# Causal mask carried in spare rows of the second transposed-score product

**Profiler page.** The page is one execution under the profiler, slowest core; times in us unless marked ns, Lnnn a source line. Parts: engine busy times, 40 slices in busy tenths (PEclk is TensorE's granted clock), DMA queues, the critical chain, the costliest instruction groups (busy, mean ns, idle before and its releaser), DMA issues.

```text
span 396.7 us, 14408 instructions
## 1 busy us (share of the span) xinstructions
PE 366.2 (92%) x4734; PEld 266.3 (67%) x4734; DVE 355.3 (90%) x1305; ACT 296.9 (75%) x566; POOL 232.2 (59%) x204
## 2 busy tenths in 40 slices
PE   6566899999999999999999999999899986999994
PEld 2223577777777777777877778778699943566663
DVE  5878889999999999999999999999987789899996
ACT  1676988899888898899988989899864363455551
POOL 8105577767677677767777677774660023455553
PEclk9889999999999999999999999999999989899998
DMA  8499543455334543455334543455000000000003
GB/s 195 87 219 230 141 90 81 90 120 114 80 80 104 118 96 80 87 111 118 81 80 101 117 100 80 86 117 147 10 3 2 3 0 2 0 0 0 0 0 107
DMA packets 42477, 32.51 MB, mean 82 GB/s; under 512 B 10033, under 2 KB 41937, under 8 KB 42449
## 3 DMA queue, kind: packets, MB, share of 16 engines
q1 hardware_dynamic: 42448, 32.14, 36.8%
HBM read 5.85 MB, written 1.05 MB: 17 GB/s over the span
## 4 chain that ended last, share of the span: by engine, by line
PE 72%; DVE 15%; issue 7%; ACT 3%; DMA 1%; SPq 1%; DVEq 1%; ACTq 0%
PE bank L968 10%; PE bank L969 10%; PE bank L970 10%; PE bank L1073 7%; PE bank L1059 7%; PE bank L1060 7%; PE bank L1087 4%; PE bank L1089 4%; PE bank L1088 4%; PE bank L1127 4%; PE bank L1061 3%; DVE arena L770 3%; DVE arena L946 2%; DVE arena L786 1%; DVE arena L778 1%
## 5 line engine op out<-in xcount | busy, mean ns | idle before, releaser
L424 POOL TENSOR_TENSOR arena<-arena 128x512 f16<-128x512 f32 x152 | 179.7, 1192 | 79.3 <-ACT arena L531 68.8
L968 PE MATMUL bank<-arena 128*128 (+3 forms) x528 | 119.3, 260 | 12.1 <-DVE arena L936 5.1
L969 PE MATMUL bank<-arena 128*128 (+3 forms) x528 | 120.7, 261 | 0.0
L770 DVE CUSTOM_DVE_ANT_0 arena<-bank,arena 128x128 bf16<-128x128 f32 (+3 forms) x256 | 117.5, 487 | 2.4 <-issue 2.1
L970 PE MATMUL bank<-arena 128*128 (+3 forms) x528 | 118.4, 260 | 0.0
L524 ACT ACTIVATE arena<-bank 128x512 f32<-128x512 f32 x160 | 95.4, 597 | 19.8 <-PE bank L1061 18.7
L531 ACT ACTIVATE arena<-arena 128x512 f16<-128x512 f32 x128 | 81.3, 635 | 0.0
L1059 PE MATMUL bank<-arena 128*128 128x128 f16 (+3 forms) x256 | 76.7, 299 | 0.7 <-ACT arena L524 0.6
L1060 PE MATMUL bank<-arena 128*128 128x128 f16 (+3 forms) x256 | 73.3, 299 | 0.0
L968 PEld LDWEIGHTS bank<-arena 128*128 128x128 f16 (+1 forms) x528 | 51.9, 99 | 31.6 <-DVE arena L786 7.0
L441 POOL TENSOR_TENSOR arena<-arena 128x512 f16<-128x512 f32 x32 | 37.1, 1159 | 56.6 <-ACT arena L624 49.8
(11 more groups left out here) (97 smaller groups left out, 585.6 us busy)
## 6 DMA issues: line engine op xcount, KB each, us to landing
arena<-arena SPq DMA_DIRECT2D x64, 192.0 KB, 2.8
arena<-arena SPq DMA_DIRECT2D x64, 128.0 KB, 2.4
arena<-arena SPq DMA_DIRECT2D x64, 64.0 KB, 2.4
arena<-in_L_attn_x_dram SPq DMA_DIRECT2D x4, 256.0 KB, 4.0
arena<-in_L_ffn_up_proj_dram SPq DMA_DIRECT2D x2, 512.0 KB, 5.4
out_dram<-arena SPq DMA_DIRECT2D x4, 256.0 KB, 2.3
arena<-in_L_attn_Q_w_dram SPq DMA_DIRECT2D x1, 512.0 KB, 5.2
arena<-in_L_attn_K_w_dram SPq DMA_DIRECT2D x1, 512.0 KB, 4.5
```

The lines of the kernel that those rows point to most:

```text
L424: g.tensor_tensor(Pl[:, n[1] % 2, u, :], P32[:, (5 * n[1] + u) % 4, :], Ph[:, n[1] % 2, u, :], ALU.subtract).then_inc(pl_done, 1)
L770: v.tensor_tensor_reduce(junk[:, idx % 2, first:first + n], sn_b[idx % 2][:, first:first + n], mask[:, S - n:S], -1.0 / SC, 3e38, ALU.add, ...
L968: pe.matmul(dst, ah, bh, start=first, stop=False)
L969: pe.matmul(dst, ah, bl, start=False, stop=False)
```

**Old kernel.**

| what | value |
|---|---|
| time, median of 3 runs | 398.93 us (398.37 to 399.13) |
| the profiled execution's own time | 398.56 us |
| its span | 396.7 us |
| TensorE products busy | 366.2 us (92%), 4734 instructions |
| TensorE weight loads busy | 266.3 us (67%) |
| VectorE busy | 355.3 us (90%) |
| ScalarE busy | 296.9 us (75%) |
| GpSimd busy | 232.2 us (59%) |
| mean granted TensorE clock | 0.979 |
| DMA, moved in all | 32.51 MB |

**Reference program.**

```python
q = einsum('bpm,hmd->bphd', x, Q_w) + Q_b      # x is layer-normed; k and v likewise
logits = einsum('bqhd,bkhd->bhqk', q, k) / sqrt(64)
logits = where(triu(ones((s, s)), k=1), -100000.0, logits)
attn = einsum('bhqk,bkhd->bqhd', softmax(logits), v)
x = x + einsum('bqhd,hdm->bqm', attn, O_w) + O_b
# then: x = x + sum over experts of gate * (silu(h1) * h2) @ down, top 2 of 8
```

**Modification.** The constant rows of the second product now carry part of the mask. `stair` and `hot` are patterns of 64 rows made once by GpSimd: row r of KLO is -65504 for the keys beyond query r - 1, row r of QSH is 65504 at query r - 1 of each tile of 128, for 63 queries. Four DMAs spread them over the four rings and two heads of `stack`, 256 KB each. The second product is cut into its diagonal block of 128 columns, over all 128 partitions, and the rest, over 65 partitions; the mask product runs between them and covers the last 65 queries of the block. For the last key tile there is no rest. The memsets of the two regions of `stack` fall away, and two waits on the new semaphore are added.

```diff
-        An = f32(cut(S), QT, P)
+        an_at = cut(S)
+        An = f32(an_at, QT, P)
+
+
+        MROWS = DH - 1
+        BIG = 65504.0
+        stair, hot = (f16(an_at + i * S // 2, QT, P) for i in range(2))
...
+                    if number(m) == 0:
+                        sp.wait_ge(rows_in, 64)
...
             sp.wait_ge(const_done, 3)
+            for kind, pattern in ((KLO, stair), (QSH, hot)):
+                for h in range(2):
+                    sp.dma_start(stack[DH:P, :, kind, h, :], pattern[DH:P].rearrange("p a b -> p (a b)").unsqueeze(1)
+                                 .broadcast_to([DH, 4, S])).then_inc(rows_in, 16)
             pipeline(sp, step, prepare)
...
-            for kind in (KLO, QSH):
-                g.memset(arena[DH:P, stack_at:stack_at + 8 * 2 * S].rearrange("p (r k n) -> p r k n", r=4, k=4)[:, :, kind, :],
-                         0.0).then_inc(ident_done, 1)
+            for pattern in (stair, hot):
+                g.memset(pattern[DH:P], 0.0).then_inc(ident_done, 1)
             pool.wait_ge(ident_done, 8)
-            for h in range(2):
-                g.memset(stack[DH:DH + 1, :, KLO, h, :], SC).then_inc(ident_done, 1)
+            g.affine_select(out=stair[DH:P], in_=stair[DH:P], compare_op=ALU.is_ge, fill=-BIG, base=-1,
+                            pattern=[[0, QT], [-1, P]], channel_multiplier=1).then_inc(ident_done, 1)
+            g.affine_select(out=hot[DH:P], in_=hot[DH:P], compare_op=ALU.not_equal, fill=BIG, base=-1,
+                            pattern=[[0, QT], [-1, P]], channel_multiplier=1).then_inc(ident_done, 1)
             pool.wait_ge(ident_done, 10)
-            g.memset(dummy[:, 1:2], 0.0).then_inc(const_done, 1)
+            g.memset(stair[DH:DH + 1], SC).then_inc(const_done, 1)
             pool.wait_ge(const_done, 3)
...
             def scores_t(m, u):
                 idx, r = 5 * m[1] + u, m[1] % 4
+                if number(m) == 0 and u == 0:
+                    pe.wait_ge(rows_in, 64)
                 if u == 0:
                     pe.wait_ge(shift_in[m[1] % 2], halfcount(m, 16, 16))
                 wait(pe, exp_done, count(m, 5, u - 1))
@@ -1057,8 +1072,11 @@
                     dst = st_b[idx % 2][:, first:first + S - P * j]
                     st = stack[:, r, :, h]
                     pe.matmul(dst, st[:, KHI, keys], st[:, QHL, rows], start=True, stop=False)
-                    pe.matmul(dst, st[:, KLO, keys], st[:, QSH, rows], start=False, stop=False)
-                    mm = pe.matmul(st_b[idx % 2][:, first:first + P], identb, mask_t, start=False, stop=True)
+                    pe.matmul(dst[:, 0:P], st[:, KLO, keys], st[:, QSH, keys], start=False, stop=False)
+                    mm = pe.matmul(dst[:, MROWS:P], identb, mask_t[:, MROWS:P], start=False, stop=(j == QT - 1))
+                    if j < QT - 1:
+                        mm = pe.matmul(dst[:, P:], st[0:DH + 1, KLO, keys], st[0:DH + 1, QSH, P * (j + 1):S],
+                                       start=False, stop=True)
                 mm.then_inc(st_mm, 1)
```

More of the change, by code:

```diff
@@ L170, in build @@
         ident_done, const_done = sem("ident_done"), sem("const_done")
+        rows_in = sem("rows_in")
         stat_done, ln_done = sem("stat_done"), sem("ln_done")
```

**Forecast.** The prediction took TensorE to bound the kernel where the change acts: 398.9 - 6.1 (6.7 removed, 0.6 added) + 0.4 for the first steps + 1.0 for VectorE = 394.2, given as 394.3 us, range 392.6 to 398.6.

**After the run.** The edit saved 0.59% of the run time.

| what | before | after |
|---|---|---|
| time, median (lowest to highest), 6 runs each | 398.75 us (398.37 to 399.35) | 395.97 us (394.88 to 397.35) |
| the profiled execution, its span | 398.56 us, 396.7 us | 394.88 us, 393.1 us |
| TensorE products busy | 366.2 us, 4734 | 359.3 us, 4926 |
| VectorE, ScalarE, GpSimd busy | 355.3, 296.9, 232.2 us | 351.3, 295.8, 226.9 us |
| mean granted TensorE clock | 0.979 | 0.987 |

The ratio of the times is 0.9941, 95% interval 0.9924 to 0.9958: 2.8 us faster by the medians. The profiled execution after is the fastest of its six.

What follows compares the result with a forecast made beforehand.

Steps and rivals of the forecast that it cites:

- TensorE bounds the kernel here, so its time removed should mostly leave the end: Steady stage: TensorE is busy 39.93 of 40 us, so TensorE time removed there should mostly shorten the kernel; net 6.1 us.
- The mask product, 26 ns less for each of 256, 6.7 us: TensorE's mask products: narrowing from 128 to 65 columns saves about 26 ns on each of 256, 6.7 us removed.
- The cut of the second product in two, 3 ns for each of 192 more products, 0.6 us: Second product, split for three of four key tiles: 192 more products at 3 ns beyond their columns, 0.6 us added.
- The first one or two steps give nothing back, 0.4 us lost: First one or two of 32 steps: they wait on VectorE and transfers, not on TensorE, so 0.4 us is lost.
- VectorE becomes nearly equal; I take another 1 us off: Steady steps: VectorE, 95% busy, becomes nearly equal to TensorE, which saves 0.19 us per 8 us step; 1 us of gain lost.
- The start at zero: Kernel start: GpSimd's fills shrink, 1 MB more constants (about 5.6 us) should just fit before the first duplicating transfer; zero effect.
- The way to the other side: Second product: 65-row weights or neighbours load without overlap, 192 extra products waiting perhaps 60 ns, 11.5 us more, about 404 us; slower 0.12.

**Why the prediction was right about the sign and too high about the gain.**

The forecast was 394.3 us, 4.6 us under before, with a range from 392.6 to 398.6; measured were 395.97 us, 2.8 us under (ratio 0.9941, interval 0.9924 to 0.9958). The time lies inside the range, and the gain is three fifths of the forecast: TensorE's saving was put 0.7 to 0.9 us too high, and the loss on its way to the end about 1.3 us too low.

**The main cause of what was measured.** The change takes 0.65 us of TensorE time from every four steps of attention (31.94 to 31.29 us of products), 5.2 us over 32 steps. Only 0.33 us of each 0.65 reaches the loop (32.50 to 32.17 us), 2.6 us over 32 steps, which is the gain within its uncertainty. The other half turned into waiting of TensorE, 0.56 us before and 0.88 after (the level is rough, the growth is not: the waits that can be pointed at add to 0.33 and 0.67 us). Half of the growth, 0.16 us, sits in one step of four, which takes 8.31 us with either kernel, and still does with no mask product at all. That this step gave nothing back is shown; why it takes 8.31 us is told next.

**What holds that step.** In it VectorE copies the probabilities to 16 bits and then fetches a bias. Behind the bias ScalarE makes the high halves of the query and key while VectorE makes a row-maximum reduction, both done within 0.1 us of each other; behind both VectorE makes the low halves, for which TensorE waits. The copy takes 0.73 us where 0.42 is its shortest, because a subtraction of GpSimd is still running for 0.44 us after it is issued. With that subtraction cut to half its columns, and all else kept, the copy took 0.42 us and the step 8.00 us instead of 8.31. With VectorE's work ahead of the copy cut by 0.27 us instead, the copy grew to 0.82 us and the step stayed at 8.31. With the bias ahead of the copy, the bias waited, 0.47 us instead of 0.16; ScalarE then started 0.33 us sooner, but copy and reduction kept VectorE's low halves, and the step took 8.22 us. How the wait comes round from TensorE to GpSimd's subtraction of the next step was not followed link by link. Nor was the subtraction shortened in the kernel before, so what the change is worth without this wait is not measured.

**"TensorE bounds the kernel here, so its time removed should mostly leave the end."** Two thirds right for three steps of four, which gave back 0.11 us of about 0.16 each, and wrong for the fourth, which gave nothing. It rested on busy shares: 39.93 of 40 us. That share covers waits up to the length of a record, 0.19 us and more. In the kernel before, the fourth step's wait of 0.23 us was invisible in it and visible from start to start: a mask product started at 202.02 and the next product at 202.31, where 0.06 us was the pace. The figure to take beforehand was the period of four steps, 32.50 us, against the sum of the products' pace, 31.94, and the period of each step: 8.31 us in one, 8.04 to 8.11 in the others, with the same products in all four.

**The mask product, 26 ns less for each of 256, 6.7 us.** Right: the median distance to the next start went from 56 to 29 ns, 27 ns, 6.9 us in all.

**The cut of the second product in two, 3 ns for each of 192 more products, 0.6 us.** Too low. A second product of 512, 384 or 256 columns took 216, 163 or 109 ns; its two parts take 56 + 167, 56 + 115 and 56 + 61 ns, 7 to 8 ns more, 1.4 us for 192. The sums of TensorE's products over four steps, which are rougher, give 0.15 to 0.27 us, 1.2 to 2.1 us over 32 steps. Hardly any of it was felt: with the mask product narrowed and nothing split the kernel took 396.12 us, against 395.97 with the whole change, and four steps took 32.13 us against 32.17. "TensorE: Matmul & The Clock Gate" of the Trainium skill, section "Wait — 56ns, not 53.3ns?", puts the fixed cost of a product at about 2.5 ns over its columns; the 56 and 216 ns of full products agree with it, the 61, 115 and 167 ns of products over 65 partitions (128, 256 and 384 columns) are about 5 ns longer than that.

**The first one or two steps give nothing back, 0.4 us lost.** About right: in the profiled pair the first two steps took 6.89 and 8.00 us before and 6.88 and 7.99 after, where two steps save TensorE 0.3 us.

**"VectorE becomes nearly equal; I take another 1 us off."** This is the step that failed, by size and by mechanism. What was lost between TensorE's saving and the loop's is 2.6 us (8 times 0.32). And it isn't VectorE's load: with 1.07 us less VectorE work in four steps they took 32.17 us as before that cut. For half of it, it is the order of waits through GpSimd, VectorE and ScalarE in the one step of 8.31 us. In the other three steps TensorE also gained waits of about 0.06 us, in two of them at the transposes of the attention output, behind VectorE's second low half; that half of the loss is read from the trace, was not tried by itself, and its cause stays open.

**The start at zero.** Left open. The first duplicating transfer goes out at 16.08 us instead of 17.66, and the constants fill the queue between 14 and 17 us (share 1.09 instead of 0.00), so the extra 1 MB did not fit in before it: 5.6 us of transfer do not go into the 3.7 us from 14 to 17.66 us. Nor did it delay anything that shows. The new fills and transfers with the old products took 398.08 us against 398.52, ratio 0.9986, interval 0.9968 to 1.0004: no effect that can be told, and up to 1.3 us of gain not excluded. The profiled pair shows 1 us gained there; the first transpose of the row maxima, at 29.70 us in it, is the earliest of ten profiles, and kernels with the same fills had it as late as 31.50.

**The way to the other side**, 65-row weights that don't overlap at 60 ns each, did not occur: the product behind them starts after 5 ns more, not 60. Its 404 us (398.9 - 6.1 + 11.5) left out the 1.4 us of losses that the forecast itself had.

**What to carry to other kernels.**

Before pricing a cut on a busy engine, take the period of the loop from one instruction that occurs once a step, and the sum of the engine's start-to-start times; the difference is about what it already waits, and a step that is closed by such a wait gives little or nothing back. Look at each step of the unrolled body by itself, since one of four can be closed by other engines. An operation whose length differs from step to step (here a copy of 0.42 to 0.73 us) is waiting inside its record: look at what the neighbouring engine runs at that moment.

**What the runs showed of the hardware.**

VectorE and GpSimd held each other up, with no semaphore between them and nothing in the list of waits. VectorE's copy from 32 to 16 bits in SBUF took 0.42 us alone and 0.73 to 0.82 when it began 0.44 to 0.54 us before the end of a subtraction of GpSimd, and then ended 0.28 us after that one; a bias copy of two columns took 0.16 and 0.47. In the loop GpSimd's subtractions kept their 1.15 to 1.17 us. Behind the loop it was the other way round: a subtraction of GpSimd that began under a long VectorE operation took 2.92 us and ended 1.03 us after that one (kernel after):

```profile
285.65 2.28 DVE L751 TENSOR_TENSOR arena<-arena 128x2048 f32<-128x2048 f32 x1
286.04 2.92 POOL L437 TENSOR_TENSOR arena<-arena 128x512 f16<-128x512 f32 x1 [0.86 <-ACT arena L544]
```

At the start of the kernel before, four passes of 128 columns took 3.22 us under GpSimd's long fills, and 1.24 us with the short ones. VectorE's operations that read a PSUM bank kept their length (0.75 us) beside GpSimd. "SBUF — State Buffer" of the Trainium skill, section "SBUF: two separate sides", describes a port pair that the two share and that whoever starts first holds for its whole instruction; the runs agree, and halving the GpSimd operation, which is the test of it, freed the copy.

A product over 65 partitions, among products over 128, cost about 5 ns more from its start to the next (61, 115, 167 ns against 56, 109, 163); with changing weights for each product, 128 columns went through at 56 ns and 65 columns at 29 to 30.
